# Cross attention: one expert's weight split in six pieces over three batches, affinity matmuls one chunk a block, x2 stored before the context load

**Profiler page.** How to read it: one execution, slowest core, us unless ns; L and a number is a source line. 1 busy time by engine, 2 the same in 40 slices (tenths; PEclk the granted TensorE clock), 3 DMA queues, 4 the chain that set the end, 5 groups by cost and what they waited for, 6 DMA issues and landing times. The chain is left out here.

```text
span 1029.1 us, 17730 instructions
## 1 busy us (share of the span) xinstructions
PE 930.2 (90%) x5301; PEld 513.2 (50%) x5301; DVE 696.1 (68%) x1836; ACT 745.3 (72%) x1414; POOL 300.5 (29%) x349
## 2 busy tenths in 40 slices
PE   5599999999999999999999998996179999999992
PEld 2134444444444433333333333332169998998991
DVE  5367777887778777265575664585447887787783
ACT  1488878787878869898899985893046766866861
POOL 4042314041322112002122222123333444443443
PEclk9699999999999989999999996997579999999996
DMA  8988689959696786696696684551262543453450
GB/s 218 208 224 225 154 223 262 230 175 210 195 230 171 198 219 119 155 261 108 149 186 134 132 159 86 125 119 42 70 227 105 179 178 115 158 205 124 164 216 31
DMA packets 74844, 172.04 MB, mean 167 GB/s; under 512 B 16657, under 2 KB 36039, under 8 KB 64712
## 3 DMA queue, kind: packets, MB, share of 16 engines
q1 hardware_dynamic: 67944, 156.36, 59.9%
q0 software_dynamic: 6496, 14.16, 4.0%
q10 hardware_dynamic: 320, 0.52, 0.2%
HBM read 122.23 MB, written 53.73 MB: 171 GB/s over the span
## 5 line engine op out<-in xcount | busy, mean ns | idle before, releaser
L773 ACT ACTIVATE probs<-sc 128x512 f32<-128x512 f32 x1024 | 530.3, 609 | 123.4 <-DVE sc L864 83.9
L508 PE MATMUL sc<-qst,kst 57*128 57x512 f32 (+1 forms) x1024 | 262.1, 474 | 14.6 <-DMA qst<-s_qk 12.7
L864 DVE TENSOR_TENSOR sc<-sc,strip 128x308 f32<-128x308 f32 (+1 forms) x512 | 192.0, 429 | 100.1 <-PE sc L508 98.8
L520 PE MATMUL ot<-probs,vals 128*32 128x512 f32 x1600 | 214.0, 607 | 0.1
L508 PEld LDWEIGHTS sc<-qst,kst 57*128 57x128 f32 (+1 forms) x1024 | 117.8, 188 | 177.9 <-ACT probs L773 132.6
L1735 ACT ACTIVATE f_h<-f_h_ps,par 128x384 f32<-128x384 f32 x104 | 60.8, 586 | 32.0 <-PE f_h_ps L1645 32.0
L1812 DVE TENSOR_TENSOR f_h_lo<-f_h,f_h_hi 128x384 fp32r<-128x384 f32 x104 | 66.5, 639 | 13.7 <-DVE f_h_hi L1810 5.7
L1893 POOL DMA_INDIRECT home<-s_x,get_ids x45 | 53.2, 1183 | 75.0 <-issue 42.6
L1810 DVE CAST f_h_hi<-f_h 128x384 fp32r<-128x384 f32 x104 | 37.0, 356 | 41.2 <-ACT f_h L1735 41.0
L520 PE MATMUL ms<-probs,vals 128*32 128x512 f32 x448 | 62.9, 637 | 0.0
L1906 POOL DMA_INDIRECT out<-f_normed,f_put_ids x39 | 43.0, 1103 | 64.6 <-ACT f_normed L1769 56.2
(11 more groups left out here) (189 smaller groups left out, 1619.5 us busy)
## 6 DMA issues: line engine op xcount, KB each, us to landing
s_qk<-w_hi SPq DMA_DIRECT2D x32, 512.0 KB, 7.1
strip<-in_w_all SPq DMA_DIRECT2D x16, 1024.0 KB, 7.9
f_raw<-in_w_all SPq DMA_DIRECT2D x14, 1024.0 KB, 6.7
s_x<-x SPq DMA_DIRECT2D x8, 1026.0 KB, 10.4
kst<-s_qk SPq DMA_DIRECT2D x32, 256.0 KB, 6.0
qst<-s_qk SPq DMA_DIRECT2D x32, 256.0 KB, 7.0
s_x_parts<-split SPq DMA_DIRECT2D x16, 512.0 KB, 3.1
kst<-s_ctx_parts SPq DMA_DIRECT2D x32, 256.0 KB, 6.1
```

The costliest lines, as they stand in the source:

```text
L508: nc.tensor.matmul(sc[j][:], kst[at:at + rows, i, P * c:P * c + P], qst[at:at + rows, i, :], start=True, stop=True).then_inc(scored, 1)
L520: last = nc.tensor.matmul(sums_bank(n, g)[32 * j:32 * j + 32, :], vals[:, c, 4 * g + j, :], probs[:, k % KEPT, j, :], start=(c == 0), stop ...
L773: nc.scalar.activation(probs[:, k % KEPT, j, :], sc[j][:], ACT.Exp, scale=scale).then_inc(exped, 1)
L864: nc.vector.tensor_tensor(sc[j][:, lo:hi], sc[j][:, lo:hi], band_backwards(rank_of(4 * g + j), at, hi - lo), ALU.add).then_inc(biased, 1)
```

**Starting point.**

| what | value |
|---|---|
| time, median of 3 runs | 1029.28 us (1028.71 to 1029.91) |
| profiled execution, its own time | 1030.96 us |
| span in the trace | 1029.1 us |
| PE busy | 930.2 us (90%) |
| ACT busy | 745.3 us (72%) |
| DVE busy | 696.1 us (68%) |
| GpSimd busy | 300.5 us (29%) |
| mean granted TensorE clock | 0.947 of full |

**Task.**

```python
x = layernorm(x + self_attention(x))            # q, k, v projections, relative bias, output projection
x = layernorm(x + cross_attention(x, ctx, ctx)) # no projections, scale 1/16; this result is x2 below
aff = x @ centroids.T                           # (4096, 8) affinities
assign = argmax(aff, axis=1)                    # the expert of each token
alpha = sigmoid(max of aff)                     # its gate
for e in range(8):
    h = layernorm(xs, ln_g[e], ln_b[e])
    ye = xs + relu(h @ w1[e].T + b1[e]) @ w2[e].T + b2[e]
x = layernorm(x + alpha * y + (1 - alpha) * xs)
```

**Patch.** Expert 0's split: before, four pieces (two high parts, two rests, each 128 x 2048) in cross batch 5 at blocks 1, 8, 10 and 11; after, two high parts of 128 x 2048 in batch 3 and four rests of 128 x 1024 in batches 4 and 5, at blocks 1 and 15. `turn_x2` stands one block earlier, `affinities` takes one chunk of 128 tokens in each of blocks 12 to 15 where it took two chunks in each of blocks 13 and 14. Choosing, counting and placing move into the next batch (blocks 0, 1 and 2), and so do the gate's exponential and the scatter of the token numbers. Only the last body keeps them at its end, for batch 6. The store of x2 is issued before the load of the next context, and waits for the normalised copy too.

```diff
-        SPLIT_AT = B - 3
+        SPLIT_AT = B - 5
...
         def store_last(sp):
             sp.wait_ge(weighed, B)
+            sp.wait_ge(have_hat, B)
...
             def store_x2(c):
                 sp.wait_ge(weighed, c + 1)
+                sp.wait_ge(have_hat, c + 1)
...
+                if c > 1:
+                    store_x2(c - 2)
                 if c < B - 1:
                     load_context(c + 1)
-                if c > 1:
-                    store_x2(c - 2)
...
-            def affinities(c, half):
-                pe.wait_ge(x2_read, 2 * (c + 1))
-                for t in range(2 * half, 2 * half + 2):
-                    for d in range(DC):
-                        last = nc.tensor.matmul(ms[0][:, E * t:E * t + E], x2T[:, d, P * t:P * t + P], centroids[:, d, :],
-                                                start=(d == 0), stop=(d == DC - 1))
-                if half == 1:
+            def affinities(c, t):
+                if t == 0:
+                    pe.wait_ge(x2_read, 2 * (c + 1))
+                for d in range(DC):
+                    last = nc.tensor.matmul(ms[0][:, E * t:E * t + E], x2T[:, d, P * t:P * t + P], centroids[:, d, :],
+                                            start=(d == 0), stop=(d == DC - 1))
+                if t == NC - 1:
                     last.then_inc(aff_mm, 1)
...
             def end_cross(c, k):
+                if k == 1 and c > 0:
+                    count_experts(c - 1)
                 if 3 <= k < 7:
                     turn_out(c, k - 3)
-                if k in (10, 11):
-                    turn_x2(c, k - 10)
-                if k in (13, 14):
-                    affinities(c, k - 13)
-                if k == 15:
+                if k in (9, 10):
+                    turn_x2(c, k - 9)
+                if c < B - 2 and k >= 12:
+                    affinities(c, k - 12)
+                if c == B - 2 and k in (12, 13):
+                    affinities(c, 2 * k - 24)
+                    affinities(c, 2 * k - 23)
+                if c == B - 2 and k == 15:
                     count_experts(c)
...
-                    if c > 0 and k == 15:
+                    if c > 1 and k == 0:
+                        sigmoid_exp(c - 2)
+                    if c == B - 1 and k == 15:
                         sigmoid_exp(c - 1)
...
-                if c == B - 1:
-                    hat_x2(c)
+
+            def keep_gate(c):
                 dve.wait_ge(decayed, c + 1)
...
-            def split_w0(step):
...
+            def high_w0(m):
...
+                nc.vector.tensor_copy(w_hi0[:, m, :], raw0[:, m, :]).then_inc(w0_hi_ready, 1)
+
+            def low_w0(m, part):
+                some = slice(F * part, F * part + F)
...
+                nc.vector.tensor_tensor(w_lo0[:, m, some], raw0[:, m, some], w_hi0[:, m, some].bitcast(F32), ALU.subtract).then_inc(w0_lo_ready, 1)
...
+                    last = c == B - 1
+                    if c > 1 and k == 0:
+                        choose(c - 2)
+                        keep_gate(c - 2)
                     if k == 2:
                         normalise(n - 1, G - 1)
+                    if c > 1 and k == 2:
+                        give_places(c - 2)
...
-                    if k in (11, 12):
-                        keep_x2T(c - 1, k - 11)
-                    if k == 14:
+                    if last and k == 14:
+                        choose(c - 1)
+                    if k == (13 if last else 14):
                         hat_x2(c - 1)
+                    if last and k == 15:
+                        give_places(c - 1)
+                        keep_gate(c - 1)
...
-                    if k == 13:
-                        choose(c - 1)
-                    if k == 15:
-                        give_places(c - 1)
-                    if c == SPLIT_AT and k in (1, 8, 10, 11):
-                        split_w0((1, 8, 10, 11).index(k))
+                    if c == SPLIT_AT and k in (1, 15):
+                        high_w0(k // 15)
+                    if c in (SPLIT_AT + 1, SPLIT_AT + 2) and k in (1, 15):
+                        low_w0(c - SPLIT_AT - 1, k // 15)
...
-                if c > 0:
+                if c > 1:
+                    list_tokens(pool, c - 2, exact)
+                if c == B - 1:
                     list_tokens(pool, c - 1, exact)
```

More of the change, by code:

```diff
@@ L232, in attention @@
         st_ids, st_last_ids = (ctx.enter_context(nc.semaphore(name)) for name in ("st_ids", "st_last_ids"))
-        ids_moved, pstep = sem("ids_moved"), sem("pstep")
+        ids_moved, pstep, gate_step = sem("ids_moved"), sem("pstep"), sem("gate_step")
         ld_w0, w0_hi_ready, w0_lo_ready = sem("ld_w0"), sem("w0_hi_ready"), sem("w0_lo_ready")
@@ L1030, in give_places @@
                 last.then_inc(moved_on, 1)
-                dve.wait_ge(moved_on, 5 * c + 1)
+                dve.wait_ge(moved_on, 3 * c + 1)
                 nc.vector.tensor_tensor(rank[:], ms[1][:, 0:NC * E].rearrange("p (t e) -> p t e", e=E), counts[:, 0:NC, :],
@@ L1035, in give_places @@
                 nc.vector.tensor_tensor(worse[:], rank[:], chosen[:], ALU.mult).then_inc(moved_on, 1)
-                dve.wait_ge(moved_on, 5 * c + 2)
+                dve.wait_ge(moved_on, 3 * c + 2)
                 nc.vector.tensor_reduce(place[:], worse[:], AX.X, ALU.add).then_inc(moved_on, 1)
-                dve.wait_ge(moved_on, 5 * c + 3)
+                dve.wait_ge(moved_on, 3 * c + 3)
                 wait(dve, st_ids, ids_stored(exact, c))
                 nc.vector.tensor_scalar(place_i[:], place[:], float(STEP), None, ALU.mult).then_inc(placed, 1)
-                if c == B - 1:
-                    hat_x2(c)
+            def keep_gate(c):
@@ L1044, in give_places @@
                 dve.wait_ge(decayed, c + 1)
[L1045 to L1048, removed]
+                nc.vector.tensor_scalar(decay[:], decay[:], 1.0, None, ALU.add).then_inc(gate_step, 1)
+                dve.wait_ge(gate_step, 2 * c + 1)
+                nc.vector.reciprocal(best[:], decay[:]).then_inc(gate_step, 1)
@@ L1049, in give_places @@
+                dve.wait_ge(gate_step, 2 * c + 2)
                 nc.vector.tensor_copy(x2[:, :, C], best[:]).then_inc(weighed, 1)
-            def split_w0(step):
[L1052 to L1062, removed]
+            def high_w0(m):
+                dve.wait_ge(ld_w0, 32)
+                for s in st_parts:
+                    dve.wait_ge(s, 16 * B)
+                nc.vector.tensor_copy(w_hi0[:, m, :], raw0[:, m, :]).then_inc(w0_hi_ready, 1)
@@ L1064, in test_sums @@
+            def low_w0(m, part):
+                some = slice(F * part, F * part + F)
+                dve.wait_ge(w0_hi_ready, m + 1)
+                for i in range(2):
+                    dve.wait_ge(st_xp[i], 16 * B)
+                nc.vector.tensor_tensor(w_lo0[:, m, some], raw0[:, m, some], w_hi0[:, m, some].bitcast(F32), ALU.subtract).then_inc(w0_lo_ready, 1)
             def test_sums(number_of_test, groups, least, most):
@@ L1093, in make_plan @@
             def make_plan():
-                dve.wait_ge(moved_on, 5 * B)
+                dve.wait_ge(moved_on, 3 * B)
                 def link(ins, n):
@@ L1226, in cross_body @@
                         stats_of_x2(c - 1, range(0, 2))
+                    if k in (10, 11):
+                        keep_x2T(c - 1, k - 10)
                     if k == 10:
                         stats_of_x2(c - 1, range(2, NC))
-                    if k in (11, 12):
-                        keep_x2T(c - 1, k - 11)
-                    if k == 14:
+                    if last and k == 14:
+                        choose(c - 1)
+                    if k == (13 if last else 14):
                         hat_x2(c - 1)
+                    if last and k == 15:
+                        give_places(c - 1)
+                        keep_gate(c - 1)
                     if c == 1 and k in (0, 1):
                         clear_rows(k)
-                    if k == 13:
-                        choose(c - 1)
-                    if k == 15:
-                        give_places(c - 1)
-                    if c == SPLIT_AT and k in (1, 8, 10, 11):
-                        split_w0((1, 8, 10, 11).index(k))
+                    if c == SPLIT_AT and k in (1, 15):
+                        high_w0(k // 15)
+                    if c in (SPLIT_AT + 1, SPLIT_AT + 2) and k in (1, 15):
+                        low_w0(c - SPLIT_AT - 1, k // 15)
                     if c == B - 1 and k == 4:
@@ L1279, in vector_program @@
             give_places(B - 1)
+            hat_x2(B - 1)
+            keep_gate(B - 1)
             make_plan()
```

**Estimate beforehand.** Cross attention was taken as bound by ACT's exponentials plus gaps waiting for PE's score tiles. Savings of 9.3 + 1.5 + 5.5, about 16 us, gave a forecast of 1013 us, range 1007 to 1021 us.

**After the run.** Faster: a run takes 1.5% less time than it did.

| | before | after |
|---|---|---|
| median of the runs | 1028.99 us (1027.48 to 1029.91, 4 runs) | 1014.10 us (1011.39 to 1016.83, 4 runs) |
| profiled execution: its time, its span | 1030.96 us, 1029.1 us | 1011.83 us, 1010.0 us |
| mean granted TensorE clock | 0.947 | 0.957 |

The ratio is 0.9845, with a 95% interval of 0.9808 to 0.9882: 14.9 us less. On a second chip the changed kernel had 0.9857 (0.9821 to 0.9892).

A forecast was written before the change was run, and what follows sets the result against it.

The forecast's parts named there:

- 9.3 us excess of batch 5: Cross attention, batch 5: 45.14 us on ACT against 35.85 in batch 4; the excess was to vanish nearly whole.
- by itself it is worth little: Storing x2 earlier removes a DMA wait on DVE and lets the turning move up a block; no size given.
- 9.3 + 1.5 us: Batches 5 and 6 in cross attention: 9.3 us from batch 5's excess, 1.5 us from batch 6's slow start.
- 0.9 us a batch: One affinity chunk a block, instead of two bursts, saves ACT 0.9 us in each of six batches, about 5.5 us.
- fits PE's slack: Affinities, one chunk a block: about half a burst, most of it within PE's slack in a block.
- Nothing was expected behind cross attention: After cross attention: nothing there takes back the forecast gain of about 16 us; no further term is given.
- placing fits: Block 2, ahead of the additions: some 2 us of small operations just fit where DVE idled 2.21 us.
- the rival: Late placing stalls PE some 2 us at block 3 in seven batches, low clock too, ending at 1033 us; slower: 0.04.
- 10.8 + 5.5 us: Whole forecast gain in cross attention: 9.3 + 1.5 us for batches 5 and 6, 5.5 us for affinities; about 16 us.

**Why the time was right, and half of its reason wrong.**

**What made the kernel faster.** The kernel before stalled in cross attention whenever the copies of the turned x2 came too late for PE's affinity matmuls, or x2 itself for PE's turning; the scores, and with them ACT's exponentials, queue behind PE. Two things made them late: the store of x2 to memory, which must be done before x2 is written anew, and the pieces of the weight split. The change takes both off: the store leaves earlier in a batch, and x2 is turned earlier with no long piece of the split in front. In the profiled runs the batches 5 and 6 fell from 82.8 to 71.1 us, and that is 11.7 of the 12.9 us that the seven batches gave.

**The step that failed: which of the two it was.** The prediction put the 9.3 us excess of batch 5 down to rests of 2.28 us standing in front of the copies, and said of the earlier store that "by itself it is worth little". With the split moved alone in the kernel before, as the change moves it, the kernel was no faster (ratio 1.0001, 0.9971 to 1.0032), and batches 3 and 6 stalled instead, where DVE waited 6.73 and 6.47 us for the store. With no split at all it gained only 0.7%, and two batches still took 39.5 and 40.1 us, after DVE had waited 5.98 and 4.66 us for the store. With the store alone moved ahead it gained 0.9%, and the batch with the split still took 42.3 us, with PE waiting 2.06 us for a copy that a rest held up: that half of the reading was right. Only with the two together did the profile show no stall (no batch above 36.5 us, 1.1% gained, though the whole time does not tell this from the store alone). The profile had the store's wait in it, 4.99 us on DVE in the very batch that stalled, right ahead of the rests. A wait of 3.9 us one batch earlier had cost ACT little, which makes such a wait look harmless; but it was just within the slack, and in other profiles waits of 5.5 to 6.8 us made a batch 3.3 to 5.2 us longer.

**Why the store was late.** The scatter of the token numbers kept GpSimd from copying the values, the context load waited for that copy, and the store stood behind the load, 7.1 us after the gate was written. The order of the two DMAs mattered only through this chain. In the kernel before, the store issued ahead of the load left 0.2 us after the gate. The change also moves choosing and placing into the next batch and the scatter to that batch's end. The store then leaves 0.4 us after the gate, and with the store put back behind the context load in the changed kernel it left 2.1 us after it and the batches stayed at 35.5 us, one at 35.8.

**When a late store stalls.** DVE is ready to write x2 anew 17.6 us into a batch. The store left 9.9 to 10.7 us into batches 2 to 5 in the kernel before and 3.0 us in the changed one, and it took between 9.3 and 17.0 us from issue to landing in batches 2 to 7 of all profiled runs. What spreads it was not tried. With that spread the same code stalled in batches 2 and 4 in one run (stores of 13.2 and 12.1 us) and not in another (10.9 and 11.4 us), and even the changed kernel is not free of it: with the old split or with two bursts of affinities put back, one store took 16.98 or 16.55 us, and its batch was 0.8 or 1.1 us longer.

**The split's new place was not needed in the changed kernel.** With the four pieces put back into batch 5, that batch took 35.5 us, and the ratio to the kernel before (0.9871) cannot be told from that of the changed kernel on the same chip (0.9857). Whether x2 turned a block earlier, the earlier store or the order of the affinities makes the room was not tried apart.

**The excess as a size was right.** 9.3 + 1.5 us were expected for batches 5 and 6, and 11.7 us came. It is the excess of one profile, and a part of it was the store's and not the split's, so the size came out partly by luck.

**The affinities were put too high.** 0.9 us a batch was expected, 5.5 us in all. With the two bursts put back in the changed kernel a batch took 35.71 instead of 35.52 us, 0.19 us or about 1.1 us in six. The step that failed is that most of half a burst "fits PE's slack" and so costs ACT next to nothing. A chunk takes PE about 0.5 us, and with it a block took PE 2.20 us (scores at 609.53 and 611.73), while ACT's four exponentials take 2.06 us. So a block with a chunk is longer than ACT's block, and four blocks each paid a little (0.59, 0.2, 0.34 and 0.2 us) instead of two paying more (1.03 and 0.59 us).

**What was left out: the end.** Nothing was expected behind cross attention. The last batch gave about 2 us between the last exponential and the first copy of the last turned x2 (12.4 to 10.1 us): the affinities come a block earlier there and the normalised copy stands ahead of choosing, so DVE takes the last sum 1.6 us sooner. With the last body's order put back, the stretch took 12.7 us again.

**Right: placing fits.** Placing in front of the additions left 0.34 to 0.62 us of the 2.2 us that DVE idled there, and the rival, PE stalling some 2 us at block 3 of every batch, did not come.

So 10.8 + 5.5 us were forecast; about 11.7, 1.2 and 2.9 us came in the profiled runs, and the two errors, affinities too high and the end left out, nearly cancelled. In this part the sum came out close by luck.

**What to carry to other kernels.**

When one batch of many stalls, list everything that its late work waited for, DMA waits included, and not only the largest new piece in it; a wait that costs nothing in the other batches may simply be just inside their slack, and removing one of two causes can gain nothing. Follow a late DMA back past its own queue: here a scatter on GpSimd delayed a copy, the copy a load, and the load a store. Splitting a piece of work finer helps only where the engine has slack in each block; measure that slack from a block with the piece in it.

**What the runs showed of the hardware.**

**The clock prolongs a stall.** In the kernel before, in the stretches ahead of the stall of batch 5, in it, behind it, and after (columns: stretch, its length, busy us of PE, weight loads, DVE, ACT and GpSimd with counts, granted clock, DMA share, GB/s):

```profile
600.00:612.00 12.00, 10.88 (x71) 3.71 (x67) 6.38 (x19) 10.26 (x21) 1.63 (x3) 1.00 1.07 211
612.00:620.30 8.30, 4.67 (x32) 1.71 (x28) 8.16 (x12) 4.92 (x10) 5.38 (x5) 0.97 0.31 64
620.30:636.00 15.70, 15.62 (x66) 6.49 (x66) 5.67 (x26) 8.26 (x17) 2.27 (x4) 0.50 0.42 79
636.00:645.00 9.00, 9.00 (x56) 2.95 (x52) 4.90 (x16) 7.63 (x17) 2.44 (x4) 0.95 0.74 185
```

PE was busy 4.67 of 8.30 us, and then worked 15.7 us at a granted clock of 0.50, the 1.2 GHz level, busy all the time; ACT got through 17 operations in it, against 21 in the 12 us ahead of the stall. That is why ACT's gap of 5.92 us in batch 5 was followed by gaps of 2.75, 1.03, 0.95 and 0.95 us. In the kernel without the split the granted clock was 0.53 between 586 and 597 us; PE had been busy 7.33 of the 8 us before, and its longest idle stretch between 565 and 586 us was 0.81 us.

**DVE holds GpSimd up.** A GpSimd operation on 128 x 4 values took 2.17 us in the kernel before, where it began at 614.84 us beside a rest of the split on DVE (614.66, 2.26 us long), and ended 0.09 us after it; in the changed kernel the same one took 0.23 us. The first scatter of that batch took 1.95 us beside DVE's cast of a high part; with nothing of the split beside it, it took 1.1 us in batches 3 and 4. By the Trainium skill, SBUF — State Buffer, section SBUF: two separate sides, DVE and GpSimd share a pair of ports that one of them locks for a whole instruction, and a DVE instruction with two inputs from SBUF does so against a GpSimd one that reads SBUF; the first pair of rows agrees. By the same section of the Trainium skill, GpSimd cannot write the descriptors of its own DMAs while DVE runs an instruction in a mode that takes both ports; the longer scatter agrees, but whether the cast ran in such a mode no run here shows. This was no cause of the stall by itself, but it lengthened the scatter by 0.8 us, and the store left 7.08 us after the gate instead of 6.24 us in batches 3 and 4.

**A delay outside the change.** The start of cross batch 1, behind code that no kernel here changed, lay between 438.9 and 450.7 us in 14 profiled runs. What sets it was not tried.
